# Attention scores as four row groups of 32 in place of two of 64

## The chip, the core and the metric

The kernel runs on one NeuronCore of a Trainium2 chip: TensorE (matmuls, with weight loads of its own), VectorE (DVE), ScalarE (ACT), GpSimd (POOL) and SyncE (SP, which here issues the transfers). The metric is the device time of one execution in microseconds, as the median of several runs.

## What is computed

Four layers follow one another, each added to its input. The change touches the first one alone, a single-head attention over the 16384 pixels of a 48 x 128 x 128 image:

```python
q, k, v = (tok(q), tok(k), tok(v))          # 16384 tokens of 48 channels
q = _l2norm(q)
k = _l2norm(k)
attn = jnp.einsum('bnc,bmc->bnm', q, k) * temperature
attn = jax.nn.softmax(attn, axis=-1)
out = jnp.einsum('bnm,bmc->bnc', attn, v)
```

The other three are a gated convolution with an 8 x 8 Fourier filter, a state-space scan and a box sampler.

## The kernel before

`attend` (from L568) handles 32 blocks of 512 queries. For each block it goes over all 16384 keys, 128 at a time, so 128 key tiles. A *unit* is two key tiles, one from each half of the keys, and there are 64 units to a block (`UNITS`), 2048 in all.

Queries and keys are unit vectors, kept as a high and a low float16 half in DRAM (`qk_halves`). A score needs hi x hi, hi x lo and lo x hi: three times 48 rows of contraction. They are cut into three chunks of 64 rows: 48 rows of one of the products and 16 more (`tails`) in which low meets low. The chunks of the first key tile lie on partitions 0 to 63 and those of the second on 64 to 127, so a unit's scores are six matmuls (L640), three steps of two on two row groups of the array. Each writes 128 keys x 512 queries to PSUM; a unit takes one of three score slots of two banks.

ACT takes the exponential of a unit, 128 x 1024, into a float32 ring of six places (L691). TensorE multiplies the values by it in two parts: the upper 16 bits, read in place as bfloat16 (`weigh_high`, L652, four matmuls on two column groups), and the rest as float16 (`weigh_low`, L659, two matmuls), which DVE has to subtract first (L702). `sums` has two banks, one for each of two blocks in turn.

The order on TensorE is written out by hand, in batches of `BATCH` = 3 units: the high sums of three units, their low sums, then the scores of three new units, which run `AHEAD` = 6 units ahead of those weighed. A score waits until the exponential has emptied its slot (`prob_ready`), a high sum for the exponential, a low sum for DVE (`low_ready`); ACT and DVE wait for a free ring place (`used`).

Once a block, ACT copies the finished sums of the block before (`copy_sums`, L686, after the unit with number 6), and TensorE projects them (`project`, L665, after weighing the unit with number 12). From unit 18 to 49 DVE divides that block in eight pieces: every four units a reciprocal (L709) and two units later a product (L714), each behind that unit's subtraction. POOL adds the result to the image (L625).

SyncE loads the queries of a block into one of two slots (`load_queries`, L598 and L599, eight transfers), and the keys once, at the start, in eight pieces of eight transfers (`load_keys`, L607 and L608). The order there is: queries of block 0, all key pieces, queries of block 1; each later load waits until the scores of the block two before are done. Scores of block 0 wait for their key piece, and each block's first score for its queries.

Of the kernel before, what the change touches and what calls it, by code (L numbers as in the profile page):

```python
# [20 lines left out]
F16 = mybir.dt.float16  # L21
# [3 lines left out]
ACT = mybir.ActivationFunctionType  # L25
# [3 lines left out]
C = 48  # L29
H = W = 128  # L30
NPIX = H * W
# [5 lines left out]
BLK = 512  # L37
P = 128
# [118 lines left out]
def wait_past(eng, sem, value):  # L157

    if not isinstance(value, int) or value > 0:
        eng.wait_ge(sem, value)  # L160
# [27 lines left out]
KT = 128  # L188
NKT = NPIX // KT
NQB = NPIX // BLK  # L190
KHALF = NPIX // 2
UNITS = KHALF // KT
ALL_UNITS = NQB * UNITS
BATCH = 3
CHUNK = 64
TAIL = CHUNK - C
KPIECES = 8
KCOLS = KHALF // KPIECES
RING = 2 * BATCH
PIECES = 8  # L200
AHEAD = 2 * BATCH
PROJECT_AT = 12
INVERT_FROM = 18
QUARTERS = [slice(W + k * NPIX // 4, W + (k + 1) * NPIX // 4) for k in range(4)]
# [363 lines left out]
def attend(nc, image, halves, values, out_w, bound, temp):  # L568


    with ExitStack() as ctx:
        n = Names(nc, ctx, "att")
        keys = n.sb("keys", [P, 3, KHALF], F16)
        queries = n.sb("queries", [P, 2, 3, BLK], F16)
        prob = n.sb("prob", [P, RING, 2 * BLK])
        prob_lo = n.sb("prob_lo", [P, RING, 2 * BLK], F16)
        prob_hi = prob[:, :, :].bitcast(BF16).rearrange("p r (q h) -> p r q h", h=2)[:, :, :, 1]
        sums_sb = n.sb("sums_sb", [P, BLK])
        rden = n.sb("rden", [P, BLK])
        scores = n.ps("scores", [P, BATCH, 2 * BLK])  # L580
        sums = n.ps("sums", [P, 2, BLK])
        scores_ready, prob_ready, low_ready, used, sums_copied = (n.sem(s) for s in (
            "scores_ready", "prob_ready", "low_ready", "used", "sums_copied"))
        q_loaded, k_loaded = [n.sem(f"q_loaded{k}") for k in range(2)], [n.sem(f"k_loaded{k}") for k in range(KPIECES)]
        projected, inverted, divided, added = (n.sem(s) for s in ("projected", "inverted", "divided", "added"))
        block = ctx.enter_context(nc.Block())
        q_hi, q_lo = halves[0, LO, :], halves[1, LO, :]
        k_hi, k_lo = halves[0, HI, :], halves[1, HI, :]
        tops, tails = [slice(r * CHUNK, r * CHUNK + C) for r in range(2)], [slice(r * CHUNK + C, (r + 1) * CHUNK) for r in range(2)]
        piece_units = UNITS // KPIECES  # L590

        @block.sync
        def _(sp):
            def load_queries(b, slot):
                px = ds(b * BLK, BLK)
                for r in range(2):
                    for j, src in enumerate((q_hi, q_hi, q_lo)):
                        sp.dma_start(queries[tops[r], slot, j, :], src[:, px]).then_inc(q_loaded[slot], 16)  # L598
                    sp.dma_start(queries[tails[r], slot, :, :],  # L599
                                 q_lo[:, px].rearrange("(j p) q -> p j q", p=TAIL)).then_inc(q_loaded[slot], 16)  # L600

            def load_keys(piece):
                cols = slice(piece * KCOLS, (piece + 1) * KCOLS)
                for r in range(2):
                    px = slice(r * KHALF + cols.start, r * KHALF + cols.stop)
                    for j, src in enumerate((k_hi, k_lo, k_hi)):
                        sp.dma_start(keys[tops[r], j, cols], src[:, px]).then_inc(k_loaded[piece], 16)  # L607
                    sp.dma_start(keys[tails[r], :, cols],  # L608
                                 k_lo[:, px].rearrange("(j p) q -> p j q", p=TAIL)).then_inc(k_loaded[piece], 16)
            load_queries(0, 0)  # L610
            for piece in range(KPIECES):
                load_keys(piece)
            load_queries(1, 1)
            with sp.Fori(1, NQB // 2) as pair:
                for slot in range(2):
                    sp.wait_ge(scores_ready, (pair * 2 + slot - 1) * UNITS)
                    load_queries(pair * 2 + slot, slot)
# [9 lines left out]

        @block.tensor
        def _(pe):
            def score(u):  # L630
                b, g, slot = u // UNITS, u % UNITS, u // UNITS % 2
                if g == 0:
                    pe.wait_ge(q_loaded[slot], 128 * (b // 2 + 1))
                if b == 0 and g % piece_units == 0:
                    pe.wait_ge(k_loaded[g // piece_units], 128)
                wait_past(pe, prob_ready, u + 1 - BATCH)
                for j in range(3):
                    for r in range(2):
                        part = slice(r * CHUNK, (r + 1) * CHUNK)
                        last = nc.tensor.matmul(scores[:, u % BATCH, r * BLK:(r + 1) * BLK], keys[part, j, g * KT:(g + 1) * KT],  # L640
                                                queries[part, slot, j, :], start=j == 0, stop=j == 2)
                last.then_inc(scores_ready, 1)

            def weigh_high(u):
                b, g, slot = u // UNITS, u % UNITS, u // UNITS % 2
                if g == 0:
                    wait_past(pe, divided, (b - 1) * PIECES)
                pe.wait_ge(prob_ready, u + 1)
                for r in range(2):
                    for side in range(2):  # L650
                        part = slice(side * CHUNK, (side + 1) * CHUNK)
                        nc.tensor.matmul(sums[part, slot, :], values[:, r * UNITS + g, part],  # L652
                                         prob_hi[:, u % RING, r * BLK:(r + 1) * BLK], start=g == 0 and r == 0, stop=False)

            def weigh_low(u):
                g, slot = u % UNITS, u // UNITS % 2
                pe.wait_ge(low_ready, u + 1)
                for r in range(2):
                    last = nc.tensor.matmul(sums[r * CHUNK:(r + 1) * CHUNK, slot, :], values[:, r * UNITS + g, 0:CHUNK],  # L659
                                            prob_lo[:, u % RING, r * BLK:(r + 1) * BLK], start=False, stop=g == UNITS - 1)  # L660
                last.then_inc(used, 1)

            def project(b):
                pe.wait_ge(sums_copied, b + 1)
                nc.tensor.matmul(sums[0:SPAN, b % 2, :], out_w[:, :], sums_sb[:, :], start=True, stop=True).then_inc(projected, 1)  # L665

            for u0 in range(0, ALL_UNITS + AHEAD, BATCH):
                weighed = [u for u in range(u0 - AHEAD, u0 - AHEAD + BATCH) if 0 <= u < ALL_UNITS]
                for u in weighed:
                    weigh_high(u)  # L670
                for u in weighed:
                    weigh_low(u)
                for u in weighed:
                    if u >= UNITS and u % UNITS == PROJECT_AT:
                        project(u // UNITS - 1)
                for u in range(u0, u0 + BATCH):
                    if u < ALL_UNITS:
                        score(u)
            project(NQB - 1)

        @block.scalar
        def _(act):
            def copy_sums(b):
                act.wait_ge(used, (b + 1) * UNITS)
                wait_past(act, projected, b)
                nc.scalar.copy(sums_sb[:, :], sums[:, b % 2, :]).then_inc(sums_copied, 1)  # L686

            for u in range(ALL_UNITS):
                act.wait_ge(scores_ready, u + 1)
                wait_past(act, used, u + 1 - RING)  # L690
                nc.scalar.activation(prob[:, u % RING, :], scores[:, u % BATCH, :], ACT.Exp, bias=bound[:, 0:1],  # L691
                                     scale=temp[:, 0:1]).then_inc(prob_ready, 1)
                if u >= UNITS and u % UNITS == RING:
                    copy_sums(u // UNITS - 1)
            copy_sums(NQB - 1)
# [1686 lines left out]
```

## Time and profile before

| | |
|---|---|
| median of 3 runs (lowest, highest) | 7660.45 us (7656.73, 7662.22) |
| the profiled execution, its time | 7662.55 us |
| its span | 7660.7 us |
| attention: first score, last division | 336.6 us, 3229 us |
| busy over the span | PE 81%, DVE 90%, ACT 68%, POOL 45% |
| mean granted TensorE clock over the span | 0.945 of 2.4 GHz |

Times are in microseconds from the span's start. PE is TensorE's matmuls and PEld its weight loads; SPq is a transfer that SyncE issues. In the timeline, neighbouring instructions of one kind are merged into a row with their count, its length reaching from the first start to the last end. Matmuls of TensorE overlap, so the time between starts says more than their length.

### The profile page before, as it was taken

The numbers are of one execution on the slowest core, as the hardware profiler recorded it, in microseconds if no ns is written. First come the engines' busy times: TensorE is split into PE (matmuls) and PEld (weight loads), VectorE is DVE, ScalarE is ACT, GpSimd is POOL, SyncE is SP. The second block draws the span as 40 slices with busy tenths as digits, with TensorE's granted clock in tenths as the row PEclk, the third lists the DMA queues.
The fourth block names the chain that finished last, engine by engine and source line by source line (L and its number), as shares of the span: only waits on it lengthen the run. The fifth ranks groups of instructions, "written<-read, shape, count | busy, mean of one in ns | idle before, by whom it ended". The sixth has DMA issues, their size and how long they took to land. (4 is left out here: it accounts for less than half of the span.)

```text
span 7660.7 us, 153021 instructions
## 1 busy us (share of the span) xinstructions
PE 6211.3 (81%) x60611; PEld 2813.6 (37%) x61120; DVE 6876.4 (90%) x6268; ACT 5192.4 (68%) x5274; POOL 3442.9 (45%) x1790
## 2 busy tenths in 40 slices
PE   6899999999999999899767777777777777745331
PEld 3444444444444444366323333333333333323220
DVE  8789999999999999889779999999999999965676
ACT  3388888888888888633368888888888888832000
POOL 2000000000000000100159999999999999935777
PEclk9999999999999999999889999999999999977665
DMA  1300000000000000000110000000000000022222
GB/s 35 61 5 5 5 7 6 5 5 5 5 5 5 7 5 5 4 1 0 32 58 6 6 6 6 6 6 6 6 6 6 6 6 6 6 51 71 82 82 81
DMA packets 117246, 138.62 MB, mean 18 GB/s; under 512 B 50028, under 2 KB 96396, under 8 KB 115484
## 3 DMA queue, kind: packets, MB, share of 16 engines
q1 hardware_dynamic: 91776, 76.07, 3.9%
q0 software_dynamic: 24576, 50.36, 2.4%
q8 instruction: 466, 7.63, 0.4%
q10 hardware_dynamic: 256, 3.15, 0.3%
q14 instruction: 172, 1.41, 0.1%
HBM read 93.83 MB, written 35.65 MB: 17 GB/s over the span
## 5 line engine op out<-in xcount | busy, mean ns | idle before, releaser
L1733 POOL TENSOR_TENSOR k_image<-k_image,s_b 128x1024 f32<-128x1024 f32 x1152 | 2702.2, 2357 | 115.9 <-ACT k_image L1651 82.7
L691 ACT ACTIVATE att_prob<-att_scores,a_bound,a_temp 128x1024 f32<-128x1024 f32 x2048 | 2322.9, 1202 | 556.1 <-PE att_scores L640 555.9
L702 DVE TENSOR_TENSOR att_prob_lo<-att_prob 128x1024 f16<-128x1024 f32 x2048 | 2434.8, 1237 | 251.8 <-ACT att_prob L691 234.1
L640 PE MATMUL att_scores<-att_queries,att_keys 64*128 64x512 f16 x12288 | 1447.3, 378 | 18.9 <-DMA att_keys<-qk_halves 18.9
L625 POOL TENSOR_TENSOR k_image<-k_image,att_rden 48x512 f32 x32 | 68.0, 2125 | 3097.6 <-DVE att_rden L714 3097.6
L1651 ACT COPY k_image<-h_du 128x1024 f32<-128x1024 f32 x1152 | 1167.3, 1013 | 321.6 <-PE h_du L1585 321.5
L1696 DVE TENSOR_TENSOR_SCAN h_state_odd<-h_keep,k_image 128x1024 f32<-128x1024 f32 x576 | 1320.2, 2326 | 0.0
L1657 ACT ACTIVATE h_keep<-h_keep,h_decay 128x1024 f32<-128x1024 f32 x1152 | 1256.7, 1091 | 74.1 <-PE h_keep L1574 50.5
L1574 PE MATMUL h_keep<-h_rows,h_spread 128*128 128x512 bf16 x2303 | 697.0, 384 | 514.4 <-DVE h_state_odd L1696 264.0
L652 PE MATMUL att_sums<-att_prob,a_values 128*64 128x512 bf16 x8192 | 1056.2, 391 | 0.0
L640 PEld LDWEIGHTS att_scores<-att_queries,att_keys 64*128 64x128 f16 x12288 | 543.9, 94 | 878.5 <-issue 313.7
L1585 PE MATMUL h_du<-h_rows,h_spread 128*128 128x512 bf16 x1796 | 584.2, 384 | 117.9 <-issue 80.3
L1696 DVE TENSOR_TENSOR_SCAN k_image<-h_keep,h_state_odd,k_image 128x1024 f32<-128x1024 f32 x288 | 660.3, 2326 | 0.0
L1696 DVE TENSOR_TENSOR_SCAN k_image<-h_keep,k_image 128x1024 f32<-128x1024 f32 x288 | 642.9, 2266 | 7.4 <-POOL k_image L1733 7.1
L652 PEld LDWEIGHTS att_sums<-att_prob,a_values 128*64 128x64 f16 x8192 | 401.0, 108 | 601.8 <-issue 289.0
L1919 POOL DMA_INDIRECT b_shared<-cells,b_index x512 | 495.6, 968 | 224.5 <-issue 152.1
L659 PE MATMUL att_sums<-att_prob_lo,a_values 128*64 128x512 f16 x4096 | 553.9, 378 | 0.0
L1574 PEld LDWEIGHTS h_keep<-h_rows,h_spread 128*128 128x128 bf16 x2304 | 132.8, 97 | 1078.1 <-DVE h_state_odd L1696 489.9
L1969 PE MATMUL b_ps_t<-k_ident,b_mean 128*48 128x128 f32 x128 | 33.6, 418 | 453.0 <-DVE b_mean L2085 453.0
L2002 ACT ACTIVATE b_act<-b_ps_c,b_b,b_back 112x512 f32<-112x512 f32 x32 | 24.9, 777 | 518.1 <-PE b_ps_c L178 518.1
L1603 PE MATMUL h_y<-h_state_odd,s_c 128*32 128x192 f32 x4096 | 323.9, 336 | 1.8 <-DVE h_state_odd L1696 1.8
L1603 PE MATMUL h_y<-k_image,s_c 128*32 128x192 f32 x4096 | 323.7, 336 | 0.0
(292 smaller groups left out, 6904.4 us busy)
## 6 DMA issues: line engine op xcount, KB each, us to landing
y_rows<-h_y_sb SPq DMA_DIRECT2D x1024, 3.0 KB
att_queries<-qk_halves SPq DMA_DIRECT2D x256, 48.0 KB, 1.8
parts<-t_part SPq DMA_DIRECT2D x48, 192.0 KB, 2.5
h_rows<-parts SPq DMA_DIRECT2D x128, 72.0 KB
b_shared<-cells,b_index POOLq DMA_INDIRECT x512, 2.6
att_keys<-qk_halves SPq DMA_DIRECT2D x64, 96.0 KB, 6.7
cells<-b_shared SPq DMA_DIRECT2D x4, 1536.0 KB, 5.1
qk_halves<-qkv_hi SPq DMA_DIRECT2D x32, 112.0 KB, 1.8
```

The costliest lines, as they stand in the source:

```text
L640: last = nc.tensor.matmul(scores[:, u % BATCH, r * BLK:(r + 1) * BLK], keys[part, j, g * KT:(g + 1) * KT], queries[part, slot, j, :], star ...
L652: nc.tensor.matmul(sums[part, slot, :], values[:, r * UNITS + g, part], prob_hi[:, u % RING, r * BLK:(r + 1) * BLK], start=g == 0 and r == ...
L659: last = nc.tensor.matmul(sums[r * CHUNK:(r + 1) * CHUNK, slot, :], values[:, r * UNITS + g, 0:CHUNK], prob_lo[:, u % RING, r * BLK:(r + 1 ...
L691: nc.scalar.activation(prob[:, u % RING, :], scores[:, u % BATCH, :], ACT.Exp, bias=bound[:, 0:1], scale=temp[:, 0:1]).then_inc(prob_ready, 1)
L702: nc.vector.tensor_tensor(prob_lo[:, u % RING, :], prob[:, u % RING, :], prob_hi[:, u % RING, :], ALU.subtract).then_inc(low_ready, 1)
L1574: last = nc.tensor.matmul(keep[:, k % 2, cols], spread[:, 0, slot, :], rows[:, c % 2, cols], start=True, stop=True)
L1585: last = nc.tensor.matmul(du[:, cols], spread[:, 1, slot, :], rows[:, c % 2, cols], start=True, stop=True)
L1603: last = nc.tensor.matmul(out, b_c[stat][:, c * CH + t0:c * CH + t0 + TB], h[:, s0:s0 + d1 - d0, t0:t0 + TB], start=stat == 2, stop=stat == 4)
L1651: nc.scalar.copy(du_sb[k % 3], du[:, :]).then_inc(du_copied, 1)
L1657: nc.scalar.activation(keep[:, k % 2, :], keep[:, k % 2, :], ACT.Exp, scale=decay[:, ds(g * SLOTS + k // STEPS * SLOTS + k % SLOTS, 1)]).t ...
L1696: nc.vector.tensor_tensor_scan(out=state[c % 2][:, slot, :], data0=keep[:, k % 2, :], data1=drive[k % 3], initial=initial, op0=ALU.mult, o ...
L1733: nc.gpsimd.tensor_tensor(drive[k % 3], du_sb[k % 3], b[:, c * CH:(c + 1) * CH], ALU.mult).then_inc(drive_ready, 1)
```

## The change

Scores are cut into five chunks: four of 32 rows and one of 16, with no low x low rows. The keys lie in quarters, not halves: four key tiles, one of each quarter, occupy the four row groups of 32 partitions. One call of `score` now makes the scores of two units, 20 matmuls in five steps of four, in two of the three slots, and signals both units at its end. Batches are of two units, `AHEAD` is 4, the ring stays at six. A key tile's place in `values` follows the quarters (`key_tile`). Each query load and each key piece becomes 24 transfers (six rectangles for each row group) in place of eight.

```diff
-KHALF = NPIX // 2
-UNITS = KHALF // KT
+KQUARTER = NPIX // 4
+QUADS = KQUARTER // KT
+UNITS = 2 * QUADS
-BATCH = 3
+BATCH = 2
+SLOTS_S = 3
 CHUNK = 64
-TAIL = CHUNK - C
+GROUP = 32
+CHUNKS = 5
-RING = 2 * BATCH
+RING = 6
-AHEAD = 2 * BATCH
+AHEAD = 4
...
+        half_c = C - GROUP
+        def chunk_parts(first, second, third):
+            return ((0, 0, GROUP, first, 0), (1, 0, half_c, first, GROUP), (1, half_c, GROUP, second, 0),
+                    (2, 0, GROUP, second, half_c), (3, 0, GROUP, third, 0), (4, 0, half_c, third, GROUP))
...
-                for r in range(2):
-                    for j, src in enumerate((q_hi, q_hi, q_lo)):
-                        sp.dma_start(queries[tops[r], slot, j, :], src[:, px]).then_inc(q_loaded[slot], 16)
-                    sp.dma_start(queries[tails[r], slot, :, :],
-                                 q_lo[:, px].rearrange("(j p) q -> p j q", p=TAIL)).then_inc(q_loaded[slot], 16)
+                for r in range(4):
+                    for j, p0, p1, src, c0 in chunk_parts(q_hi, q_hi, q_lo):
+                        sp.dma_start(queries[r * GROUP + p0:r * GROUP + p1, slot, j, :],
+                                     src[c0:c0 + p1 - p0, px]).then_inc(q_loaded[slot], 16)
...
-            def score(u):
-                b, g, slot = u // UNITS, u % UNITS, u // UNITS % 2
+            def score(n):
+                b, g, slot = n // QUADS, n % QUADS, n // QUADS % 2
...
-                wait_past(pe, prob_ready, u + 1 - BATCH)
-                for j in range(3):
-                    for r in range(2):
-                        part = slice(r * CHUNK, (r + 1) * CHUNK)
-                        last = nc.tensor.matmul(scores[:, u % BATCH, r * BLK:(r + 1) * BLK], keys[part, j, g * KT:(g + 1) * KT],
-                                                queries[part, slot, j, :], start=j == 0, stop=j == 2)
-                last.then_inc(scores_ready, 1)
+                wait_past(pe, prob_ready, 2 * n + 2 - SLOTS_S)
+                for j in range(CHUNKS):
+                    for r in range(4):
+                        part = slice(r * GROUP, r * GROUP + (GROUP if j < 4 else half_c))
+                        last = nc.tensor.matmul(scores[:, (2 * n + r // 2) % SLOTS_S, r % 2 * BLK:(r % 2 + 1) * BLK],
+                                                keys[part, j, g * KT:(g + 1) * KT], queries[part, slot, j, :],
+                                                start=j == 0, stop=j == CHUNKS - 1)
+                last.then_inc(scores_ready, 2)
+            def key_tile(u, r):
+                return (2 * (u % 2) + r) * QUADS + u % UNITS // 2
...
-                for u in range(u0, u0 + BATCH):
-                    if u < ALL_UNITS:
-                        score(u)
+                if u0 < ALL_UNITS:
+                    score(u0 // 2)
```

## Rows read from the trace of the kernel before

**Rows 1.** The page, part 1: busy us, share of the span and instructions of each engine.

```profile
PE 6211.3 (81%) x60611; PEld 2813.6 (37%) x61120; DVE 6876.4 (90%) x6268; ACT 5192.4 (68%) x5274; POOL 3442.9 (45%) x1790
```

**Rows 2.** Stretches of the span: busy PE, PEld, DVE, ACT, POOL, then granted clock, DMA.

```profile
800.00:1200.00 400.00, 400.00 (x3420) 163.62 (x3418) 365.02 (x357) 323.10 (x289) 8.61 (x4) 1.00 0.02 5
```

**Rows 3.** The page, part 5: costliest groups, busy, mean ns, idle before and its releaser.

```profile
L691 ACT ACTIVATE att_prob<-att_scores,a_bound,a_temp 128x1024 f32<-128x1024 f32 x2048 | 2322.9, 1202 | 556.1 <-PE att_scores L640 555.9
...
L702 DVE TENSOR_TENSOR att_prob_lo<-att_prob 128x1024 f16<-128x1024 f32 x2048 | 2434.8, 1237 | 251.8 <-ACT att_prob L691 234.1
```

**Rows 4.** The timeline of one batch of three: start us, length us, engine, line, count.

```profile
1501.27 2.12 PE L640 MATMUL att_scores<-att_queries,att_keys 64*128 64x512 f16 x18
1502.13 3.40 ACT L691 ACTIVATE att_prob<-att_scores,a_bound,a_temp 128x1024 f32<-128x1024 f32 x3 [0.77 <-PE att_scores L640]
...
1503.32 1.55 PE L652 MATMUL att_sums<-att_prob,a_values 128*64 128x512 bf16 x12
1503.37 3.49 DVE L702 TENSOR_TENSOR att_prob_lo<-att_prob 128x1024 f16<-128x1024 f32 x3 [0.67 <-ACT att_prob L691]
...
1504.70 0.81 PE L659 MATMUL att_sums<-att_prob_lo,a_values 128*64 128x512 f16 x6
```

**Rows 5.** The timeline of single pairs of that batch, TensorE, in narrow windows.

```profile
1501.50 0.59 PE L640 MATMUL att_scores<-att_queries,att_keys 64*128 64x512 f16 x4
...
1503.01 0.38 PE L640 MATMUL att_scores<-att_queries,att_keys 64*128 64x512 f16 x2
...
1503.57 0.62 PE L652 MATMUL att_sums<-att_prob,a_values 128*64 128x512 bf16 x4
...
1505.13 0.38 PE L659 MATMUL att_sums<-att_prob_lo,a_values 128*64 128x512 f16 x2
1505.44 0.39 PE L640 MATMUL att_scores<-att_queries,att_keys 64*128 64x512 f16 x2
```

**Rows 6.** The timeline of TensorE at a block's projection.

```profile
1260.26 1.11 PE L665 MATMUL att_sums<-att_sums_sb,a_out_w 128*112 128x512 f32 x2
```

**Rows 7.** The timeline of SyncE: two query loads, 29 blocks apart.

```profile
425.55 1.30 SPq L598 DMA_DIRECT2D att_queries<-qk_halves  x3
...
3036.20 1.28 SPq L598 DMA_DIRECT2D att_queries<-qk_halves  x3
```

**Rows 8.** The timeline of TensorE in the scan layer: four column groups, twice.

```profile
5000.97 0.53 PE L1603 MATMUL h_y<-k_image,s_c 128*32 128x192 f32 x8
```

**Rows 9.** The timeline at the attention's end: TensorE waits for VectorE.

```profile
3217.54 2.36 DVE L702 TENSOR_TENSOR att_prob_lo<-att_prob 128x1024 f16<-128x1024 f32 x2 [0.68 <-ACT att_prob L691]
...
3219.96 0.11 PEld L659 LDWEIGHTS att_sums<-att_prob_lo,a_values 128*64 128x64 f16 x2 [0.29 <-DVE att_prob_lo L702]
```

**Rows 10.** The timeline of VectorE in the dividing half of a block.

```profile
1265.80 0.55 DVE L709 RECIPROCAL att_rden<-att_sums 48x64 f32<-48x64 f32 x1
1266.38 2.42 DVE L702 TENSOR_TENSOR att_prob_lo<-att_prob 128x1024 f16<-128x1024 f32 x2
1268.84 0.23 DVE L714 TENSOR_TENSOR att_rden<-att_sums,att_rden 48x64 f32<-48x64 f32 x1
1269.10 2.36 DVE L702 TENSOR_TENSOR att_prob_lo<-att_prob 128x1024 f16<-128x1024 f32 x2
1271.49 0.55 DVE L709 RECIPROCAL att_rden<-att_sums 48x64 f32<-48x64 f32 x1
```

**Rows 11.** The timeline of ScalarE around the copy of the sums.

```profile
1246.63 0.58 ACT L686 COPY att_sums_sb<-att_sums 128x512 f32<-128x512 f32 x1
1247.10 1.23 ACT L691 ACTIVATE att_prob<-att_scores,a_bound,a_temp 128x1024 f32<-128x1024 f32 x1
```

**Rows 12.** The timeline of the attention's start: first queries, second key piece, first scores.

```profile
325.96 1.26 SPq L598 DMA_DIRECT2D att_queries<-qk_halves  x3
...
333.31 1.35 SPq L607 DMA_DIRECT2D att_keys<-qk_halves  x3
...
336.57 6.64 PE L640 MATMUL att_scores<-att_queries,att_keys 64*128 64x512 f16 x36 [18.92 <-DMA att_keys<-qk_halves]
```

More of the change, by code:

```diff
@@ L190 @@
 NQB = NPIX // BLK
-KHALF = NPIX // 2
-UNITS = KHALF // KT
+KQUARTER = NPIX // 4
+QUADS = KQUARTER // KT
+UNITS = 2 * QUADS
 ALL_UNITS = NQB * UNITS
-BATCH = 3
+BATCH = 2
+SLOTS_S = 3
 CHUNK = 64
-TAIL = CHUNK - C
+GROUP = 32
+CHUNKS = 5
 KPIECES = 8
-KCOLS = KHALF // KPIECES
-RING = 2 * BATCH
+KCOLS = KQUARTER // KPIECES
+RING = 6
 PIECES = 8
-AHEAD = 2 * BATCH
+AHEAD = 4
 PROJECT_AT = 12
@@ L572, in attend @@
         n = Names(nc, ctx, "att")
-        keys = n.sb("keys", [P, 3, KHALF], F16)
-        queries = n.sb("queries", [P, 2, 3, BLK], F16)
+        keys = n.sb("keys", [P, CHUNKS, KQUARTER], F16)
+        queries = n.sb("queries", [P, 2, CHUNKS, BLK], F16)
         prob = n.sb("prob", [P, RING, 2 * BLK])
@@ L579, in attend @@
         rden = n.sb("rden", [P, BLK])
-        scores = n.ps("scores", [P, BATCH, 2 * BLK])
+        scores = n.ps("scores", [P, SLOTS_S, 2 * BLK])
         sums = n.ps("sums", [P, 2, BLK])
@@ L588, in attend @@
         k_hi, k_lo = halves[0, HI, :], halves[1, HI, :]
-        tops, tails = [slice(r * CHUNK, r * CHUNK + C) for r in range(2)], [slice(r * CHUNK + C, (r + 1) * CHUNK) for r in range(2)]
-        piece_units = UNITS // KPIECES
+        piece_quads = QUADS // KPIECES
+        half_c = C - GROUP
+        def chunk_parts(first, second, third):
+            return ((0, 0, GROUP, first, 0), (1, 0, half_c, first, GROUP), (1, half_c, GROUP, second, 0),
+                    (2, 0, GROUP, second, half_c), (3, 0, GROUP, third, 0), (4, 0, half_c, third, GROUP))
         @block.sync
@@ L595, in load_queries @@
                 px = ds(b * BLK, BLK)
-                for r in range(2):
-                    for j, src in enumerate((q_hi, q_hi, q_lo)):
-                        sp.dma_start(queries[tops[r], slot, j, :], src[:, px]).then_inc(q_loaded[slot], 16)
-                    sp.dma_start(queries[tails[r], slot, :, :],
-                                 q_lo[:, px].rearrange("(j p) q -> p j q", p=TAIL)).then_inc(q_loaded[slot], 16)
+                for r in range(4):
+                    for j, p0, p1, src, c0 in chunk_parts(q_hi, q_hi, q_lo):
+                        sp.dma_start(queries[r * GROUP + p0:r * GROUP + p1, slot, j, :],
+                                     src[c0:c0 + p1 - p0, px]).then_inc(q_loaded[slot], 16)
             def load_keys(piece):
                 cols = slice(piece * KCOLS, (piece + 1) * KCOLS)
-                for r in range(2):
[L605 to L609, printed above, removed]
+                for r in range(4):
+                    px = slice(r * KQUARTER + cols.start, r * KQUARTER + cols.stop)
+                    for j, p0, p1, src, c0 in chunk_parts(k_hi, k_lo, k_hi):
+                        sp.dma_start(keys[r * GROUP + p0:r * GROUP + p1, j, cols],
+                                     src[c0:c0 + p1 - p0, px]).then_inc(k_loaded[piece], 16)
             load_queries(0, 0)
@@ L629, in _ @@
         def _(pe):
-            def score(u):
-                b, g, slot = u // UNITS, u % UNITS, u // UNITS % 2
+            def score(n):
+                b, g, slot = n // QUADS, n % QUADS, n // QUADS % 2
                 if g == 0:
-                    pe.wait_ge(q_loaded[slot], 128 * (b // 2 + 1))
-                if b == 0 and g % piece_units == 0:
-                    pe.wait_ge(k_loaded[g // piece_units], 128)
-                wait_past(pe, prob_ready, u + 1 - BATCH)
-                for j in range(3):
-                    for r in range(2):
-                        part = slice(r * CHUNK, (r + 1) * CHUNK)
-                        last = nc.tensor.matmul(scores[:, u % BATCH, r * BLK:(r + 1) * BLK], keys[part, j, g * KT:(g + 1) * KT],
-                                                queries[part, slot, j, :], start=j == 0, stop=j == 2)
-                last.then_inc(scores_ready, 1)
+                    pe.wait_ge(q_loaded[slot], 384 * (b // 2 + 1))
+                if b == 0 and g % piece_quads == 0:
+                    pe.wait_ge(k_loaded[g // piece_quads], 384)
+                wait_past(pe, prob_ready, 2 * n + 2 - SLOTS_S)
+                for j in range(CHUNKS):
+                    for r in range(4):
+                        part = slice(r * GROUP, r * GROUP + (GROUP if j < 4 else half_c))
[5 more added lines that the diff above has]
+                return (2 * (u % 2) + r) * QUADS + u % UNITS // 2
             def weigh_high(u):
@@ L651, in weigh_high @@
                         part = slice(side * CHUNK, (side + 1) * CHUNK)
-                        nc.tensor.matmul(sums[part, slot, :], values[:, r * UNITS + g, part],
+                        nc.tensor.matmul(sums[part, slot, :], values[:, key_tile(u, r), part],
                                          prob_hi[:, u % RING, r * BLK:(r + 1) * BLK], start=g == 0 and r == 0, stop=False)
@@ L658, in weigh_low @@
                 for r in range(2):
-                    last = nc.tensor.matmul(sums[r * CHUNK:(r + 1) * CHUNK, slot, :], values[:, r * UNITS + g, 0:CHUNK],
+                    last = nc.tensor.matmul(sums[r * CHUNK:(r + 1) * CHUNK, slot, :], values[:, key_tile(u, r), 0:CHUNK],
                                             prob_lo[:, u % RING, r * BLK:(r + 1) * BLK], start=False, stop=g == UNITS - 1)
@@ L690, in _ @@
                 wait_past(act, used, u + 1 - RING)
-                nc.scalar.activation(prob[:, u % RING, :], scores[:, u % BATCH, :], ACT.Exp, bias=bound[:, 0:1],
+                nc.scalar.activation(prob[:, u % RING, :], scores[:, u % SLOTS_S, :], ACT.Exp, bias=bound[:, 0:1],
                                      scale=temp[:, 0:1]).then_inc(prob_ready, 1)
```

## The prediction, made before the changed kernel was run

> **What bounds the kernel now.** I read the busy shares first, then stretches inside the attention and who waits there, then one batch of the attention in order of time. Over the whole span VectorE has the largest share, 90% against TensorE's 81% [rows 1]; that average spans four layers, and the change touches only the attention, from about 326 to 3230 us. Inside it, TensorE is busy 400.00 of every 400 us at a granted clock of 1.00, DVE 365, ACT 323 [rows 2]. The waits agree: ACT's idle time ahead of its 2048 exponentials, 556 us, ends on scores from TensorE, and DVE's, 234 us, on ACT [rows 3]. So TensorE is the bound, DVE is second, and the spare time between them is thin.
>
> A batch of three units takes from 1501.27 to 1505.44, 4.17 us: 2.05 of scores (nine pairs of matmuls), 1.38 of high sums (six pairs), 0.74 of low sums (three pairs) [rows 4, 5]. Pairs, because two matmuls on different row or column groups run together. A block of 64 units is 21.33 batches, 89.0 us, and one projection of 1.1 [rows 6], 90.1; the trace has 29 blocks from 425.55 to 3036.20 (the query loads that each wait for the end of a block's scores), 90.0 each [rows 7]. The sum of TensorE's own work gives the block, so nothing else sets it.
>
> **TensorE's work after the change.** A score pair starts 0.216 us after the one before it (0.23 for a batch's first); the step from the last score pair to the first high pair is 0.31 (1503.01 to 1503.32), from the last low pair to the next score 0.31; high pairs step 0.25 once and then 0.226, low pairs 0.215 [rows 4, 5]. The change makes a batch of two units: five steps of four score matmuls in place of six of two, four high pairs, two low pairs. No row has four row groups. Below, a step of four cannot be under the pair's 0.216 us, since each matmul still streams 512 columns; above, two pairs one after the other take 0.432. The nearest row is the scan layer's four column groups: eight matmuls, each with its weight load, lie within 0.53 us from first start to last end [rows 8], so TensorE issues four at once and the loads hide. I take 0.216. The batch is then 0.23 + 3 x 0.216 + 0.31 = 1.19 (scores), 0.25 + 3 x 0.226 = 0.93 (high), 0.215 + 0.31 = 0.525 (low): 2.64 us, 1.32 a unit against 1.39. The change of direction is paid per two units instead of three, which takes back part of the sixth step saved. A block would be 32 x 2.64 + 1.1 = 85.6 us, 4.5 less than now, if nothing else came late.
>
> The Trainium skill, "TensorE: Matmul & The Clock Gate", section "Measured speedup vs the span model", gives 3.07 times for four row tiles of K=32 and N=512, not 4. By that a step of four would be 4/3.07 = 1.30 pair steps, an estimate of 0.28 us. No run here shows it.
>
> **What comes late next: the low halves.** TensorE weighs a unit two batches after scoring it, before and after; but two batches are now 5.28 us and not 8.35. Follow batch n from its first score at 0. The last score step starts at 0.88. ACT started 0.42 after a unit's last pair (1501.71, i.e. 1501.50 plus a step, to 1502.13): 1.30. An exponential takes 1.20 [rows 3] and the next starts 1.10 later: ends at 2.50 and 3.60. DVE starts 0.03 after ACT's end (1503.37): 2.53; its subtractions follow each other by 1.14 (three in 3.50) and last 1.22: the second starts at 3.67, ends at 4.89 [rows 4]. At the attention's end TensorE does wait for DVE, and starts 0.06 after DVE's end (3219.90 to 3219.96) [rows 9]: 4.95. TensorE arrives at this batch's second low pair at 2.64 + 1.19 + 0.93 + 0.215 = 4.97. So an ordinary batch passes with 0.02 us to spare.
>
> But in half of each block DVE also divides the previous block's sums: every four units a reciprocal and a product, always behind the first unit of a batch. A reciprocal holds the next subtraction until 0.58 after its start and does not overlap with its neighbours (1265.80 to 1266.38); the product costs 0.26 (1268.84 to 1269.10) [rows 10]. With a reciprocal, the second subtraction starts at 2.53 + 1.22 + 0.03 + 0.58 = 4.36 and ends at 5.59; TensorE can go at 5.65 and was there at 4.97: it waits 0.68. The next batch has the product. TensorE is then 0.68 late, DVE takes it up at once (first subtraction at 5.50, second at 7.00, ready 8.28), TensorE arrives at 8.29: no wait. Then a reciprocal again, 0.68 again. Eight a block: 5.4 us. Today four such units cost DVE 5.69 us (1265.80 to 1271.49) and TensorE 5.57, and the 8.35 us of two batches swallow the difference; it falls on the path because TensorE asks 3 us earlier.
>
> ACT's copy of the sums sits between two exponentials of one batch, once a block, and moves the second by 0.47 (1246.63 to 1247.10) [rows 11]. That batch's second subtraction moves from 3.67 to 4.09, and TensorE waits 0.4.
>
> The rule for two new units, that the exponential of the first unit of the batch before is done, costs nothing: done at 2.50, TensorE comes at 2.64; this is 0.14 of cover, and if it went, each batch would pay the excess. Signalling both units together delays the first exponential, and that is in the 1.30 above. The wait of ACT and DVE for a free ring place (six units back) ends two batches earlier.
>
> Block after: 32 x 2.64 + 1.1 + 5.4 + 0.4 = 91.4 us against 90.0: +1.4, over the 31 blocks that follow the first, +43 us. Bounds: if DVE were never idle in the dividing half, 8 x 5.69 + 16 x 2.64 + 1.1 = 88.9; if the two changes of direction cost 0.24 instead of 0.31, the chain sets the pace, two ordinary batches 4.95 + 0.24 = 5.19, two with a reciprocal 5.65 + 0.24 = 5.89, so 8 x 5.19 + 8 x 5.89 + 1.1 + 0.2 of the copy = 89.9; if they cost 0.36, a batch is 2.74, the wait 0.53, the block 93.
>
> **The transfers.** SyncE issues one transfer after another, and a score waits for its queries and its key piece. Before: 8 for the queries, 8 for the first piece, 325.96 to 333.31, 0.46 us each, and the first score at 336.57, 3.3 later [rows 12]. After: 24 and 24, since each of four row groups needs six rectangles. That costs 48 x 0.46 = 22.1, issued by 348.0, first score at 350 to 351.3 (that 3.3, or 2 if less data lands sooner): 14 us later. A key piece (24 issues, 11.0 us) feeds four batches (10.6 us), so SyncE also paces block 0: the last piece is issued at 348.0 + 7 x 11.0 = 425, in by 427 to 428.3, its four batches end at 438 to 439; the next block's 24 queries, queued behind the keys on SyncE, are issued at 436 and in by 438 to 439.3. Block 1 starts then, where it started at 425.5 [rows 7]: +13. With a stall or two of a microsecond on SyncE in 110 us I take +15; if the issue time fell with the size of a rectangle, to a third, 0; with a landing 5 us longer, +20. Later queries (24 x 0.46 = 11 us a block) lie inside a block's 91 us.
>
> Other parts are worth nothing: POOL's addition still follows the divisions and nobody waits for it; fewer products of low halves and 16 rows in the last chunk leave each matmul's 512 columns; end and key-tile numbering stay alike.
>
> **Sum.** 7662.6 (the profiled execution; span 7660.7) + 43 + 15 = 7721; it lies 2 us above the runs' median, so 7719.
>
> **Rivals.**
> 1. *Forecast: slower because DVE's low halves come late.* 7690 to 7760, chance 0.62.
> 2. *Faster: DVE catches up.* Should the chain from score to low half be 0.7 us shorter than I add it, no reciprocal is waited for: 85.6 + 0.4 = 86.0, 31 x -4.0 + 15, 7552 from the median. It decides between 88.9 and 86: with DVE merely saturated, 31 x -1.1 + 15 = -19, 7641. For it: DVE runs saturated in this stretch today without TensorE waiting. Against: the rows of the batch and of the attention's end [rows 4, 9] carry each link. 0.13, most of it near 7640.
> 3. *No change: cheaper changes of direction* (89.9): 31 x -0.1 + 15, 7672. 0.10.
> 4. *Four row groups are not four times as wide.* With a step of 0.28, a third of the way from 0.216 to 0.432: 2.90 a batch, a reciprocal wait of 0.42, block 97.4, 31 x 7.4 + 18 at the start = +247, 7908. The page quoted above would mean this. 0.10.
> 5. *The change does not do what it says:* quads run as two pairs, 0.432, block 113, 31 x 23 + 35, some 8410. 0.05.
>
> **How the numbers follow.** The measurement can tell about 0.2% (15 us) from no change. The likeliest case gives 7719. Eight in ten: from 7640 (DVE saturated, leaving about 0.1 below) to 7800 (a step of 0.24 gives 7790; the wider ones above it hold 0.12). Faster 0.13, within 0.2% 0.10, slower 0.77.
>
> **What would show it.** Right: score steps of four matmuls 0.216 us apart; batches of 2.6 us alternating with 3.3 in the dividing half of a block, the excess as TensorE idle ahead of a low weight load, released by DVE's subtraction; blocks of 91.4; the first score near 350 and block 1 near 440. Wrong: TensorE still without idle time (then the step or the switch is what I mis-sized), or ACT's wait for scores ending on a score that waited for an exponential.

## The result, and the profile after

The changed kernel takes 7763.75 us (7760.91 to 7766.8), the kernel before 7660.2 in the same comparison: 1.0136 times as long, with a 95% interval of 1.0123 to 1.0149, or 104 us more. The forecast was 7719, slower, in a range of 7640 to 7800.

The page, part 1, against [rows 1]:

```profile
PE 6144.3 (79%) x68803; PEld 2679.5 (34%) x69312; DVE 6898.6 (89%) x6268; ACT 5225.2 (67%) x5274; POOL 3443.8 (44%) x1790
```

The page, part 5 (busy us, mean ns | idle before, releaser), against [rows 3]:

```profile
L701 ACT ACTIVATE att_prob<-att_scores,a_bound,a_temp 128x1024 f32<-128x1024 f32 x2048 | 2356.9, 1202 | 626.2 <-PE att_scores L646 626.2
...
L712 DVE TENSOR_TENSOR att_prob_lo<-att_prob 128x1024 f16<-128x1024 f32 x2048 | 2458.2, 1233 | 331.6 <-ACT att_prob L701 316.0
...
L646 PE MATMUL att_scores<-att_queries,att_keys 32*128 32x512 f16 (+1 forms) x20480 | 1294.0, 377 | 39.5 <-DMA att_keys<-qk_halves 36.5
...
L670 PE MATMUL att_sums<-att_prob_lo,a_values 128*64 128x512 f16 x4096 | 671.0, 382 | 151.2 <-DVE att_prob_lo L712 151.2
```

TensorE's share fell from 81% to 79%, and the busy time of its scores fell from 1447 to 1294 us. But the low sums, which had no idle time ahead of them before, now have 151 us of it, ended by DVE's subtraction. A stretch in the middle of the attention, with the columns of [rows 2]:

```profile
2000.00:2400.00 400.00, 379.47 (x4444) 141.19 (x4438) 358.61 (x345) 319.70 (x281) 10.72 (x5) 1.00 0.03 8
```

TensorE no longer fills the stretch: 379 of 400 us, at the same granted clock of 1.00. SyncE's query loads, for the block's length as in [rows 7]:

```profile
540.00 11.99 SPq L606 DMA_DIRECT2D att_queries<-qk_halves  x24
...
3135.90 11.88 SPq L606 DMA_DIRECT2D att_queries<-qk_halves  x24
```

They are 28 blocks apart, 92.71 us each; before it was 90.05. Steps of a batch, as in [rows 5] (the first two rows hold two steps of four each, the third is the fifth step alone, on 16 rows):

```profile
824.83 0.60 PE L646 MATMUL att_scores<-att_queries,att_keys 32*128 32x512 f16 x8
...
825.26 0.60 PE L646 MATMUL att_scores<-att_queries,att_keys 32*128 32x512 f16 x8
...
825.48 0.39 PE L646 MATMUL att_scores<-att_queries,att_keys 16*128 16x512 f16 x4
...
825.79 0.42 PE L663 MATMUL att_sums<-att_prob,a_values 128*64 128x512 bf16 x2
```

From 824.83 to 825.26 are two steps of four, 0.43 us, and one more to 825.48: 0.216 each, just as pairs were. From the last of them to the first high pair, 0.31. So the array does four row groups at once, and the change of direction costs what it did.

Two batches of the dividing half, in order of time, as in [rows 4, 10]:

```profile
874.22 1.22 DVE L712 TENSOR_TENSOR att_prob_lo<-att_prob 128x1024 f16<-128x1024 f32 x1
874.36 0.41 PE L670 MATMUL att_sums<-att_prob_lo,a_values 128*64 128x512 f16 x2 [0.52 <-DVE att_prob_lo L712]
...
874.70 1.26 PE L646 MATMUL att_scores<-att_queries,att_keys 32*128 32x512 f16 x20
875.47 0.23 DVE L724 TENSOR_TENSOR att_rden<-att_sums,att_rden 48x64 f32<-48x64 f32 x1
...
876.01 2.30 ACT L701 ACTIVATE att_prob<-att_scores,a_bound,a_temp 128x1024 f32<-128x1024 f32 x2 [1.05 <-PE att_scores L646]
...
877.01 0.11 PEld L670 LDWEIGHTS att_sums<-att_prob_lo,a_values 128*64 128x64 f16 x2 [0.29 <-DVE att_prob_lo L712]
877.25 1.22 DVE L712 TENSOR_TENSOR att_prob_lo<-att_prob 128x1024 f16<-128x1024 f32 x1 [0.29 <-ACT att_prob L701]
...
877.36 1.26 PE L646 MATMUL att_scores<-att_queries,att_keys 32*128 32x512 f16 x20
878.50 0.55 DVE L719 RECIPROCAL att_rden<-att_sums 48x64 f32<-48x64 f32 x1
```

At 874.36 TensorE has been idle for 0.52 us, and what releases it is DVE's subtraction behind a reciprocal. The scores start at 874.70 and at 877.36, 2.66 apart; the product stands among the subtractions of that batch. Then comes the next reciprocal, at 878.50:

```profile
879.09 2.36 DVE L712 TENSOR_TENSOR att_prob_lo<-att_prob 128x1024 f16<-128x1024 f32 x2
...
880.37 0.11 PEld L670 LDWEIGHTS att_sums<-att_prob_lo,a_values 128*64 128x64 f16 x2 [1.00 <-DVE att_prob_lo L712]
...
880.70 0.34 PEld L646 LDWEIGHTS att_scores<-att_queries,att_keys 32*128 32x128 f16 x12 [0.23 <-issue]
```

The subtraction behind it starts at 879.09, TensorE's low weights come at 880.37, 1.00 us idle behind them, and the weights of the next scores at 880.70, 3.34 after 877.36. This alternation repeats eight times a block. Over the stretch from 500 to 3100 us, the list of waits (us in total, times, longest):

```profile
PEld att_sums L670 <- DVE att_prob_lo L712: 435.4, 814, 1.0
DVE att_prob_lo L712 <- ACT att_prob L701: 241.7, 645, 1.3
```

The weight load's 0.3 us in an ordinary batch (877.01) costs nothing, since the scores still follow after 2.66; the 0.7 on top of it in the long ones does.

The 106.0 us between the spans of the two profiled executions (7766.7 and 7660.7) are made up of: 1.7 before the first query load, 21.5 from there to the first score of block 1 (99.3 to 120.8), 79.1 in blocks 1 to 30 (2.64 each), 2.5 in the last block and the end, 1.2 in the later layers.

### The profile page after: what moved, and what is told of

It reads as the page before. It is cut to its first block and busy times, and to the rows that moved or that the text cites. A ratio compares the mean times of both kernels' runs of the same rounds, so it can differ in the third digit from the quotient of the medians.

```text
span 7766.7 us, 170615 instructions
## 1 busy us (share of the span) xinstructions
PE 6144.3 (79%) x68803; PEld 2679.5 (34%) x69312; DVE 6898.6 (89%) x6268; ACT 5225.2 (67%) x5274; POOL 3443.8 (44%) x1790
## 5 line engine op out<-in xcount | busy, mean ns | idle before, releaser
L701 ACT ACTIVATE att_prob<-att_scores,a_bound,a_temp 128x1024 f32<-128x1024 f32 x2048 | 2356.9, 1202 | 626.2 <-PE att_scores L646 626.2
L646 PE MATMUL att_scores<-att_queries,att_keys 32*128 32x512 f16 (+1 forms) x20480 | 1294.0, 377 | 39.5 <-DMA att_keys<-qk_halves 36.5
L663 PE MATMUL att_sums<-att_prob,a_values 128*64 128x512 bf16 x8192 | 1125.5, 395 | 0.5 <-ACT att_prob L701 0.5
L670 PE MATMUL att_sums<-att_prob_lo,a_values 128*64 128x512 f16 x4096 | 671.0, 382 | 151.2 <-DVE att_prob_lo L712 151.2
L646 PEld LDWEIGHTS att_scores<-att_queries,att_keys 32*128 32x128 f16 (+1 forms) x20480 | 439.0, 93 | 659.7 <-ACT att_prob L701 192.5
L663 PEld LDWEIGHTS att_sums<-att_prob,a_values 128*64 128x64 f16 x8192 | 371.6, 108 | 672.1 <-ACT att_prob L701 266.7
L670 PEld LDWEIGHTS att_sums<-att_prob_lo,a_values 128*64 128x64 f16 x4096 | 226.9, 108 | 620.9 <-DVE att_prob_lo L712 488.1
```

The source lines that it names most:

```text
L646: last = nc.tensor.matmul(scores[:, (2 * n + r // 2) % SLOTS_S, r % 2 * BLK:(r % 2 + 1) * BLK], keys[part, j, g * KT:(g + 1) * KT], querie ...
L663: nc.tensor.matmul(sums[part, slot, :], values[:, key_tile(u, r), part], prob_hi[:, u % RING, r * BLK:(r + 1) * BLK], start=g == 0 and r = ...
L701: nc.scalar.activation(prob[:, u % RING, :], scores[:, u % SLOTS_S, :], ACT.Exp, bias=bound[:, 0:1], scale=temp[:, 0:1]).then_inc(prob_rea ...
```

## The experiments

The block is the mean of the 28 blocks between two query loads, as above.

| run | time, us | before beside it | ratio (95%) | block, us |
|---|---|---|---|---|
| before | 7660.2 | | | 90.05 |
| changed | 7763.75 | 7660.2 | 1.0136 (1.0123 to 1.0149) | 92.71 |
| e1_lead6 | 7583.54 | 7662.05 | 0.9896 (0.9879 to 0.9912) | 86.93 |
| e2_odd_divide | 7682.84 | 7662.05 | 1.0027 (1.0017 to 1.0036) | 90.07 |
| e3_small_add | 7742.38, one run | 7662.05 | | 92.05 |
| e4_pairs_of_two | 7748.99 | 7662.05 | 1.0114 (1.0097 to 1.0131) | 92.83 |
| e5_ring8 | 7760.01, one run | 7659.8 | | 92.71 |
| e6_start | 7742.52 | 7659.8 | 1.0108 (1.0093 to 1.0124) | 92.72 |
| e7_start_lead6 | 7558.91 | 7659.8 | 0.9871 (0.9856 to 0.9886) | 86.90 |
| e8_start_lead6_sparse | 7533.18 | 7659.8 | 0.9836 (0.9822 to 0.9849) | 85.93 |

**A longer lead (e1_lead6).**

```diff
-RING = 6
+RING = 8
-AHEAD = 4
+AHEAD = 6
```

> The changed kernel with low and high sums three batches behind the scores instead of two (AHEAD 6, ring of 8 places); nothing else is edited. Theory (TensorE waits for VectorE's low halves because it asks for them two short batches after scoring): the waits ahead of the low weight loads vanish, batches are 2.66 us throughout, also where a reciprocal falls, a block is 86.6 us instead of 92.7, and the time is 7764 - 31 x 6.1 = 7575 us. Rival 1 (VectorE is saturated in the dividing half, 5.69 us for four units against TensorE's 5.31, so no lead helps): block 89, 7650 us. Rival 2 (the loss lies in the steps of four or in the changes of direction): no change, 92.7 and 7764 us.

Measured 7583.5 us, 180 less than the changed kernel and 79 less than the kernel before. The list of waits, same stretch:

```profile
PEld att_sums L670 <- DVE att_prob_lo L712: 72.8, 150, 1.0
```

From 814 waits of this kind and 435 us to 150 and 73 us. Batches are 2.66 us throughout the dividing half, but for two late ones that stay at its end, 2.94 and 3.34. So the theory holds but for these two, and the second rival falls: neither the steps nor the changes of direction are at fault. The first rival falls in what it concludes, not in its premise. In the dividing half of e1 VectorE does run without a pause, from one reciprocal to the next in 5.62 us for four units, and TensorE's two batches take 5.31, so VectorE falls behind by 0.31 eight times in a block, 2.5 us in all. The lead that is one batch longer, 2.66 us, lends it nearly all of that time, and VectorE makes it up in the other half.

**The ring by itself (e5_ring8).**

```diff
-RING = 6
+RING = 8
```

> The changed kernel with a ring of 8 places and the lead of four units kept: the other edit of the run with lead and ring, by itself. Theory (the lead decides when TensorE asks for a low half): no change, block 92.7, 7764 us. Rival (ScalarE or VectorE waited for a free ring place): the waits shrink as with the longer lead, block 87, 7584 us.

```profile
PEld att_sums L670 <- DVE att_prob_lo L712: 434.8, 813, 1.0
```

The block stays at 92.71, with the same waits: it is the lead that mattered in e1, not the room. (The edit also moves ScalarE's copy of the sums from behind unit 6 to behind unit 8, since `copy_sums` goes by `RING`; that batch still takes 0.44 us too long.)

**The divisions behind the second unit (e2_odd_divide).**

```diff
-INVERT_FROM = 18
+INVERT_FROM = 19
```

> The changed kernel with the divisions behind the second unit of a batch instead of the first (INVERT_FROM 19 instead of 18): the same work on every engine. Theory (a reciprocal between the two subtractions of a batch delays the second by its whole length): behind the second unit it delays the next batch's first subtraction by only 0.3 us, so each wait falls from 0.70 to 0.31 us, the block from 92.7 to 89.7, 7764 - 31 x 3.1 = 7668 us. Rival (VectorE is saturated, the amount of work decides): no change, 7764 us.

Measured 7682.8 us. TensorE's low weight loads around a reciprocal:

```profile
869.50 0.11 PEld L670 LDWEIGHTS att_sums<-att_prob_lo,a_values 128*64 128x64 f16 x2 [0.62 <-DVE att_prob_lo L712]
...
872.15 0.11 PEld L670 LDWEIGHTS att_sums<-att_prob_lo,a_values 128*64 128x64 f16 x2 [0.30 <-DVE att_prob_lo L712]
...
875.12 0.11 PEld L670 LDWEIGHTS att_sums<-att_prob_lo,a_values 128*64 128x64 f16 x2 [0.63 <-DVE att_prob_lo L712]
```

The idle time ahead of the late ones is 0.62 us instead of 1.00, against 0.30 of ordinary ones: a wait of 0.32, near the 0.31 that was expected. The block is 90.07 and not 89.7, because at the end of the dividing half the delays by the last product and by GpSimd's addition now fall into one batch (3.75 instead of 3.35). The same work in another order gives back 81 us, so in the changed kernel it was the place of the reciprocal, and not the amount of VectorE's work, that set the pace. What is left of the wait is the amount of work, though. Two reciprocals of e2, with four subtractions and a product between them and no pause:

```profile
1322.47 0.55 DVE L719 RECIPROCAL att_rden<-att_sums 48x64 f32<-48x64 f32 x1
...
1328.09 0.55 DVE L719 RECIPROCAL att_rden<-att_sums 48x64 f32<-48x64 f32 x1
```

VectorE takes 5.62 us for four units, and TensorE's two batches there, 2.65 and 2.97, take just that. In the changed kernel the same stretch is 6.01 us, with a pause of 0.30 on VectorE. So of the 0.70 us of a wait there, 0.39 came from the order, which e2 takes away, and 0.31 is VectorE's own excess over TensorE's 5.31, which only more lead can cover or fewer divisions a unit can avoid.

**GpSimd's addition (e3_small_add).**

```diff
-                px = ds(b * BLK + W, BLK)
-                nc.gpsimd.tensor_tensor(image[HI, px], image[HI, px], rden[HI, :], ALU.add).then_inc(added, 1)
+                px = ds(b * BLK + W, 8)
+                nc.gpsimd.tensor_tensor(image[HI, px], image[HI, px], rden[HI, 0:8], ALU.add).then_inc(added, 1)
```

> The changed kernel with GpSimd's addition of a block's result cut to 8 of its 512 columns, so most of the attention's result is left out of the image; the order of all engines is kept. Theory (the ninth wait of a block comes from VectorE's subtraction being held up while GpSimd adds): no subtraction over 1.3 us is left, the ninth wait of 0.69 us is gone, block 92.0, 7764 - 31 x 0.69 = 7742 us. Rival (the ninth wait is backlog from the last reciprocal and product): it stays, block 92.7, 7764 us.

In the changed kernel each dividing half had a ninth late batch that the prediction has no place for. There (VectorE, GpSimd, VectorE, TensorE's weight load):

```profile
893.76 1.23 DVE L712 TENSOR_TENSOR att_prob_lo<-att_prob 128x1024 f16<-128x1024 f32 x1
...
893.97 2.15 POOL L631 TENSOR_TENSOR k_image<-k_image,att_rden 48x512 f32 x1 [90.56 <-DVE att_rden L724]
...
895.28 1.92 DVE L712 TENSOR_TENSOR att_prob_lo<-att_prob 128x1024 f16<-128x1024 f32 x1 [0.29 <-ACT att_prob L701]
...
898.39 0.11 PEld L670 LDWEIGHTS att_sums<-att_prob_lo,a_values 128*64 128x64 f16 x2 [0.99 <-DVE att_prob_lo L712]
```

The addition is issued at 893.97 while a subtraction runs until 894.99; the one at 895.28 ends at 897.20, 1.92 us later instead of 1.22, and TensorE's low weights wait until 898.39. Over all blocks, the view by line (shortest, median, longest ns), of the changed kernel:

```profile
L712 DVE TENSOR_TENSOR att_prob_lo<-att_prob x2048: 1209/1225/1921, 355.1 to 3323.5; 128x1024 f16<-128x1024 f32 x187
...
L631 POOL TENSOR_TENSOR k_image<-k_image,att_rden x32: 1258/2145/2151, 523.2 to 3334.0; 48x512 f32 x32
```

and with eight columns:

```profile
L712 DVE TENSOR_TENSOR att_prob_lo<-att_prob x2048: 1217/1225/1227, 356.9 to 3307.2; 128x1024 f16<-128x1024 f32 x187
...
L631 POOL TENSOR_TENSOR k_image<-k_image,att_rden x32: 198/1076/1080, 527.3 to 3317.7; 48x8 f32 x32
```

No subtraction is longer than 1227 ns, the ninth wait is gone, and the block is 92.05: 0.66 us less, where 0.69 was expected, so the rival falls. (That the time of this single run meets the 7742 expected is partly chance, since its later layers took 8.8 us less.) GpSimd's side tells the rest: eight columns take 198 ns when VectorE is idle (the shortest, after the last block) and 1076 beside it, 512 columns 1258 and 2145. Both grow by 0.88 us, whatever the length: the addition does not run slower, it waits for the subtraction in progress, and the next subtraction waits for it. The Trainium skill, "SBUF — State Buffer", section "SBUF: two separate sides", calls the port pair that VectorE and GpSimd share an exclusive lock held for a whole instruction, and names a VectorE instruction with two inputs in SBUF beside a GpSimd one that reads SBUF as a case of it, which these are; these rows agree.

**Batches of two, row groups of 64 (e4_pairs_of_two).** The kernel before, with

```diff
-BATCH = 3
+BATCH = 2
+SLOTS_S = 3
-RING = 2 * BATCH
+RING = 6
-AHEAD = 2 * BATCH
+AHEAD = 4
```

> The kernel before (two row groups of 64, three chunks, units scored and signalled one by one) with batches of two, a lead of four and three score slots: the second half of the change without the first. Theory: six pairs instead of five steps of four make a batch 2.65 + 0.22 = 2.87 us; the first unit's exponential starts 0.43 us earlier, because its scores are signalled alone, and TensorE asks 0.2 later, so TensorE hardly waits even behind a reciprocal: block 92.9, 7660 + 31 x 2.85 = 7748 us. Rival (the lead of four units alone makes the low halves late): the same waits of 0.7 us on top, block 98, 7910 us.

Measured 7749.0 us, block 92.83. A batch in order of time:

```profile
872.35 1.47 PE L641 MATMUL att_scores<-att_queries,att_keys 64*128 64x512 f16 x12
873.75 1.10 PE L653 MATMUL att_sums<-att_prob,a_values 128*64 128x512 bf16 x8
874.69 0.60 PE L660 MATMUL att_sums<-att_prob_lo,a_values 128*64 128x512 f16 x4
875.22 1.47 PE L641 MATMUL att_scores<-att_queries,att_keys 64*128 64x512 f16 x12
```

The wait for VectorE over 500 to 3100 us:

```profile
PEld att_sums L660 <- DVE att_prob_lo L703: 11.4, 28, 0.4
```

A batch is 2.87 us (872.35 to 875.22), TensorE is busy 400.00 us from 2000 to 2400, and its load waits for a low half 28 times in 28 blocks, where the changed kernel has 814 such waits. So the rival falls: the lead of four by itself does not make the low halves late. It does together with the shorter batch and the scores of two units signalled at once; which of these two counts for more, no run separates. And the two halves of the change pull against each other: batches of two cost TensorE 2.87 - 2 x 1.39 = 0.09 us each, or 2.8 a block (92.83 against 90.05). The steps of four would give back 2.87 - 2.65 = 0.22 each, or 6.9 a block (to the 85.93 of e8 below), but 6.8 of that goes in waits (92.71). What the changed kernel lost is thus about the cost of the smaller batch, with the gain of the steps and the waits nearly equal.

**A shorter start (e6_start).** First rows 0 to 31 of the high half go to chunks 0 and 3 in one transfer, and the same for rows 32 to 47; ScalarE issues a part.

```diff
+                for rows, chunks, c0 in ((GROUP, slice(0, 4, 3), 0), (half_c, slice(1, 5, 3), GROUP)):
+                    eng.dma_start(keys[p:p + rows, chunks, cols],
+                                  k_hi[c0:c0 + rows, px].unsqueeze(1).broadcast_to([rows, 2, KCOLS])).then_inc(k_loaded[piece], 16)
...
+            load_queries(act, 0, 0, (2, 3))
+            load_keys(act, 0, (2, 3))
```

> The changed kernel with fewer transfers to issue at the start: the two chunks of a key quarter that hold the same high rows go in one transfer, so a key piece takes 16 instead of 24, and ScalarE issues the first queries and first piece of row groups 2 and 3. Theory (the number of issues in a row sets the first score and paces block 0): 20 issues of 0.46 us ahead of the first score instead of 48, so it comes near 339 instead of 351 us, and a piece (7.4 us) no longer paces its four batches (10.6 us); block 1 starts near 429 instead of 448.5, 7764 - 19 = 7745 us. Rival (the landing of the bytes, not the issuing, sets the start): first score and block 1 stay within 3 us, 7762 us.

The start of the changed kernel (SyncE's queries, first scores, the scores of a later piece and of block 1):

```profile
327.71 10.98 SPq L606 DMA_DIRECT2D att_queries<-qk_halves  x24
...
351.47 2.32 PE L646 MATMUL att_scores<-att_queries,att_keys 32*128 32x512 f16 x20 [32.08 <-DMA att_keys<-qk_halves]
...
412.50 2.22 PE L646 MATMUL att_scores<-att_queries,att_keys 32*128 32x512 f16 x20 [3.04 <-DMA att_keys<-qk_halves]
...
448.47 1.26 PE L646 MATMUL att_scores<-att_queries,att_keys 32*128 32x512 f16 x20 [0.80 <-DMA att_queries<-qk_halves]
```

24 query issues take 10.98 us, the first score comes at 351.47. In block 0 TensorE then waits for key pieces, 3.04 us at the worst, after which 20 matmuls take 2.22 us instead of 1.26. The same stretches with the columns of [rows 2]:

```profile
400.00:409.40 9.40, 9.40 (x112) 3.58 (x108) 7.78 (x8) 8.25 (x8) 0.00 (x0) 1.00 0.17 45
409.40:412.50 3.10, 0.06 (x2) 0.00 (x2) 2.26 (x2) 0.96 (x1) 0.00 (x0) 1.00 0.15 40
412.50:414.70 2.20, 2.20 (x22) 0.66 (x24) 0.00 (x0) 0.00 (x0) 0.00 (x0) 0.53 0.18 54
416.50:425.00 8.50, 8.29 (x100) 3.03 (x96) 6.97 (x7) 6.79 (x7) 0.00 (x0) 1.00 0.19 51
```

The granted clock is 1.00 before, 0.53 behind the pause (the lower level, 1.2 GHz), and 1.00 again from 416.5. Block 1 begins at 448.47. With the short start (SyncE, ScalarE, TensorE):

```profile
327.05 5.43 SPq L604 DMA_DIRECT2D att_queries<-qk_halves  x12
...
327.07 5.59 ACTq L604 DMA_DIRECT2D att_queries<-qk_halves  x12
...
338.94 2.32 PE L651 MATMUL att_scores<-att_queries,att_keys 32*128 32x512 f16 x20 [20.21 <-DMA att_keys<-qk_halves]
```

The two queues issue side by side, the first score is at 338.94, and block 1 begins at 427.2 (query load of block 2 at 426.01): 21 us less, as measured in the time, 7742.5. The rival falls. Fewer issues and the second queue were tried together, so their shares stay open.

**Both, and both with the divisions spread (e7, e8).** e7 joins e1 and e6; e8 also has

```diff
-                if b and g >= INVERT_FROM and g < INVERT_FROM + 4 * PIECES:
-                    piece, step = divmod(g - INVERT_FROM, 4)
+                if b and g >= INVERT_FROM and g < INVERT_FROM + 5 * PIECES:
+                    piece, step = divmod(g - INVERT_FROM, 5)
```

> The lead of six units with its ring of 8 and the short start together. Theory (two independent losses): they add, 7584 - 19 = 7565 us, against 7662 before, block 87.0, two waits of 0.3 and 0.7 us left at the end of the dividing half. Rival (the quicker start is lost in block 0 behind something else): 7584 us.

> As the lead of six with the short start, and a reciprocal and a product every five units instead of every four. Theory (VectorE's debt of 5.69 - 5.31 = 0.38 us for each reciprocal and product, eight a block, 3.0 us, outgrows the 2.66 us of one more batch of lead; with five units it is 6.83 - 6.64 = 0.19 each, 1.5 a block): the last two waits vanish, block 86.0, 7565 - 31 x 1.0 = 7534 us. Rival (those waits come from GpSimd's addition alone, which stays): block 86.7, 7556 us.

e7 takes 7558.9 us, 25 less than e1 (22 when each is set against the kernel before beside it): the two gains add. Its two late batches at the end of the dividing half stay. e8 takes 7533.2, 26 less again, 1.6% under the kernel before. There the waits for VectorE are gone (3 from 500 to 3100 us, where e7 has 147), though GpSimd's addition still holds up a subtraction, to 2.30 us, so the rival falls; VectorE takes 6.76 us for five units against TensorE's 6.63, and the debt is smaller than the lead. In e8, in the middle of the attention:

```profile
2000.00:2400.00 400.00, 400.00 (x4778) 152.37 (x4776) 382.07 (x378) 343.57 (x303) 9.53 (x5) 1.00 0.03 8
```

TensorE is busy 400.00 of 400 us again, and the block is 85.93 = 32 x 2.653 + 1.03, with a batch of 2.653 (31 of them from 2000.74 to 2082.98): the sum of its own work, the figure that the change would have given had nothing else come late.

## Why the prediction was right, and where it was short

- *What bounds the kernel before*: confirmed by e4 and e8, where TensorE's own work again gives the block.
- *A step of four takes what a pair takes*, 0.216 us: measured 0.216. The rival with 0.28, and with it what the 3.07 of the Trainium skill ("TensorE: Matmul & The Clock Gate", section "Measured speedup vs the span model") would make of a step, falls: here four matmuls of 32 rows start every 0.216 us, one step right behind the other, in the time of two matmuls of 64 rows before. The rival with pairs in turn falls too.
- *Batch of 2.64 us*: 2.653.
- *The low halves come late, 0.68 us in each of eight batches with a reciprocal, none in those with a product*: 0.70, in just that pattern, shown by e1, e2 and e5. The rivals in which VectorE catches up, or a cheaper change of direction hides the loss, fall. The 5.69 us that the prediction takes for four units of VectorE is the one stretch that [rows 10] shows; most of the others in that block take 5.62.
- *The copy of the sums, 0.4*: 0.45.
- *What failed: "POOL's addition still follows the divisions and nobody waits for it."* VectorE waits for it once a block, and TensorE for VectorE, 0.69 us; e3 shows it. It was in the trace of before: the addition took 2125 ns on the mean and 1.26 us in the last block, when VectorE was done. The longest subtraction there took 2.32 us, and TensorE was still busy 400.00 of 400 us: the longer lead covered it. It is 21 us of the 45 that the forecast fell short.
- *The block of 91.4 therefore was 92.71*: 0.69 from the addition, 32 x 0.013 = 0.4 from the batch, 0.2 from the waits and the copy, less 0.07 for the projection (1.03 and not 1.1); that is 1.31 to within a tenth. Over 30 blocks and the end, 79.1 + 2.5 = 82 us and not 43.
- *The start, +15*: mis-sized, +21.5. The first score came near where it was expected (351.5, of which 1.7 lies before the attention, against 350 to 351.3), but block 0 was not paced by 0.46 us an issue: now and then a transfer started 1 to 2 us behind the one before it, 192 key issues took 96.9 us (338.73 to 435.7), 0.505 each, and TensorE met some pieces late, once with a fall of its clock. e6 shows that it was the issues; why SyncE paused stays open.

So the direction and the main mechanism held, and two terms were too small, by 39 and 6.5 us. The range reached up to 7800 because of a wider step, not because of these two; that it held the measured time is partly luck.

## What to carry to other kernels

A faster step on the engine that bounds is worth what its neighbours can follow: write the chain from a batch's first instruction back to the next use of its result, and see whether the lead, counted in time and not in batches, still covers it when the batch gets shorter. Here two batches, 5.3 us, were too few and three, 8.0, enough for all but two batches of a block, and two edited constants turned a loss of 1.4% into a gain of 1.0%. A lead is a loan, too: an engine that falls behind for half a block needs a lead that covers what it falls behind by, here 2.5 us, on top of the chain. Work that comes seldom is better placed where it delays the first of the next batch and not the second of this one: e2 shows it for the reciprocal, while the product and the addition came out worse there.

## What the runs showed that was not expected

GpSimd's addition and VectorE's subtraction exclude each other: beside a subtraction the addition takes 0.88 us longer, and the next subtraction takes 1.92 instead of 1.22 us. And the 192 transfers that SyncE issues in a row cost 0.505 us each, against 0.46 for the 24 ahead of them, since now and then one starts 1 to 2 us behind the one before.
